# Both local attentions with merged weight products per head, and softmax weights applied to rows of x

### What is the reference?

```
def _mha(x, wqs, wks, wvs, pw, pb, g, b):
    q = jnp.einsum('mld,hdk->mhlk', x, wqs)        # 16 heads, d = 128, k = 64
    k = jnp.einsum('mld,hdk->mhlk', x, wks)
    v = jnp.einsum('mld,hdv->mhlv', x, wvs)
    scores = jnp.einsum('mhqk,mhsk->mhqs', q, k) / jnp.sqrt(jnp.asarray(dk, x.dtype))
    attn = jax.nn.softmax(scores, axis=-1)
    out = jnp.einsum('mhqs,mhsv->mhqv', attn, v) - v
    m, h, l, dv = out.shape
    out = out.transpose(0, 2, 1, 3).reshape(m, l, h * dv)
    out = out @ pw + pb
    return _layernorm(out + x, g, b)
...
x = enc_input.reshape(-1, nl, d)                   # windows of nl = 32 rows
x = _mha(x, la_wqs, la_wks, la_wvs, la_pw, la_pb, la_g, la_b)
x = _ffn(x, lf_w1, lf_b1, lf_w2, lf_b2, lf_g, lf_b)
x = x.reshape(b, l // nl, nl, d).transpose(0, 2, 1, 3).reshape(-1, l // nl, d)
x = _mha(x, sa_wqs, sa_wks, sa_wvs, sa_pw, sa_pb, sa_g, sa_b)   # across the 64 windows
x = _ffn(x, pf_w1, pf_b1, pf_w2, pf_b2, pf_g, pf_b)
```

### What was edited?

Instead of q and k, the kernel forms Wq Wk^T and Wv Wo once per head on the chip (`merge_products`: 24 transposes, then 32 products of 64 rows, in ten steps that ScalarE copies out), once within the fill of the first attention and once beside the reordering of the second. Each tile then takes 16 products of 128x128 for y = x Wq Wk^T; the scores are made with the keys on the partitions, 4 products of 512 columns (8 in a step of the across pass), and turned back by a VectorE transpose ahead of the softmax; there are no values and no band: the weights, transposed, multiply the rows of x in E itself, 4 products of 32 rows and 512 columns (8), and the output projection has 16 products of 128 rows in place of 8. In the across pass y is made for the query rows alone, the scaling of the weights moves from VectorE to GpSimd, and the separate copy of the query rows goes. The raw weights of the first attention are loaded during the global attention. The order of the FP4 work among the slots shifts.

The core of the diff. Save at the buffers of the first attention, removed lines are left out here, since they stand in the code above; added lines and context are word for word.

```diff
+            for to, src in later:
+                sp.dma_start(to, src).then_inc(later_in, 16)
...
+MERGE_TURNS, MERGE_STEPS = 6, 10
+def merge_products(nc, pe, w, turned, banks, ident, merge_ps, merge_sb):
+    for s in range(MERGE_TURNS):
+        if s >= 4:
+            pe.wait_ge(merge_sb, s - 3)
+        for i in range(4):
+            n = 4 * s + i
+            raw = w["wqk"][:, n * P:(n + 1) * P] if n < 2 * HP else w["wv"][:, (n - 2 * HP) * P:(n - 2 * HP + 1) * P]
+            last = nc.tensor.transpose(banks[:, s % 4, i * P:(i + 1) * P], raw, ident[:, :])
+        last.then_inc(merge_ps, 1)
+    for s in range(MERGE_TURNS, MERGE_STEPS):
+        pe.wait_ge(merge_sb, max(s - 1, MERGE_TURNS))
+        for i in range(4):
+            at = (s - MERGE_TURNS) % 2 * 4 + i
+            for r in range(2):
+                rows = slice(64 * r, 64 * r + 64)
+                if s < MERGE_TURNS + 2:
+                    left, right = turned[rows, at, :], turned[rows, HP + at, :]
+                else:
+                    left, right = turned[rows, 2 * HP + at, :], w["wo"][rows, at, :]
+                last = nc.tensor.matmul(banks[:, s % 2 * 2 + r, i * P:(i + 1) * P], left, right, start=True, stop=True)
+        last.then_inc(merge_ps, 1)
+def merge_copy(w, turned, banks, s):
+    if s < MERGE_TURNS:
+        return turned[:, 4 * s:4 * s + 4, :].rearrange("p a n -> p (a n)"), banks[:, s % 4, :]
+    at = (s - MERGE_TURNS) % 2 * 4
+    merged = w["qk"] if s < MERGE_TURNS + 2 else w["vo"]
+    to = merged[:, :, :].rearrange("p (r i) n -> p r (i n)", r=2)[:, :, at * P:(at + 4) * P]
+    return to, banks[:, s % 2 * 2:s % 2 * 2 + 2, :]
...
-        xs = k.sb("xs", [P, 2, P])
-        qT = k.sb("qT", [P, HP, P])
-        kT = k.sb("kT", [P, HP, P])
-        v = k.sb("v", [P, 4, INNER])
+        xs = k.sb("xs", [P, 3, P])
+        yT = k.sb("yT", [P, H, P])
         z, pr, pn = k.sb("z", [P, H * W]), k.sb("pr", [P, H * W]), k.sb("pn", [P, H * W])
-        pT = k.sb("pT", [P, H, W])
-        band = k.sb("band", [P, H, P])
-        oT = k.sb("oT", [P, HP, P])
+        pT = k.sb("pT", [P, H * W])
+        zT = k.sb("zT", [P, 2, H, P])
+        turned_w = zT[:, :, :, :].rearrange("p a h n -> p (a h) n")
         mx, sm, rs = k.sb("mx", [P, H]), k.sb("sm", [P, H]), k.sb("rs", [P, H])
-        pt = k.ps("pt", [P, 2, 512])
-        pS = k.ps("pS", [P, 2, 512])
-        pO = k.ps("pO", [P, 2, 512])
+        p4 = k.ps("p4", [P, WPT, 512])
+        pS = k.ps("pS", [P, 512])
+        pX = k.ps("pX", [P, 512])
...
             def features(t, c):
                 if c == 0:
                     pe.wait_ge(x_s, upto(t))
                     if t == 0:
+                        pe.wait_ge(merge_sb, MERGE_STEPS)
+                pe.wait_ge(t_sb, upto(t - 1, 4, c - 3))
+                pe.wait_ge(o_sb, upto(t - 2, 2, c // 2 - 1))
                 for i in range(4):
+                    last = nc.tensor.matmul(p4[:, c, i * P:(i + 1) * P], w["qk"][:, 4 * c + i, :], xs[:, t % 3, :],
                                             start=True, stop=True)
                 last.then_inc(t_ps, 1)
             def scores(t):
                 pe.wait_ge(t_sb, upto(t, 4))
+                pe.wait_ge(s_T, upto(t - 1))
+                for q in range(WPT):
+                    lo = W * q
+                    last = nc.tensor.matmul(pS[lo:lo + W, :], xs[:, t % 3, lo:lo + W], yT[:, :, lo:lo + W],
+                                            start=True, stop=True, skip_group_check=True)
                 last.then_inc(scored, 1)
             def attend(t):
+                pe.wait_ge(p_T, upto(t))
+                pe.wait_ge(t_sb, upto(min(t + 1, NT - 1), 4))
+                pe.wait_ge(o_sb, upto(t - 1, 2))
+                for q in range(WPT):
+                    lo = W * q
+                    last = nc.tensor.matmul(p4[:, q, :], E[lo:lo + W, t, :], pT[lo:lo + W, :], start=True, stop=True)
                 last.then_inc(o_ps, 1)
+            def project(t, last_turn):
+                pe.wait_ge(o_sb, upto(t, 2))
+                pe.wait_ge(x_s, upto(min(last_turn, NT - 1)))
                 pe.wait_ge(y_sb, upto(t - 1))
+                for i in range(H):
+                    last = nc.tensor.matmul(y_bank, zT[:, t % 2, i, :], w["vo"][:, i, :], start=(i == 0), stop=(i == H - 1))
                 last.then_inc(y_ps, 1)
...
             for t, even, odd in slots():
+                one, two, three = (has(t - i, NT) for i in range(1, 4))
                 if one:
                     features(t - 1, 0)
                     features(t - 1, 1)
                 if has(odd, NCH):
+                    turn_x(odd)
                 if one:
                     features(t - 1, 2)
+                if has(odd, NCH):
+                    gates(odd)
+                if one:
                     features(t - 1, 3)
                 if has(odd, NCH):
                     ups(odd)
+                if odd == 0:
+                    merge_products(nc, pe, w, turned_w, p4, const["ident"], merge_ps, merge_sb)
+                if odd < 0 and has(t + 1, NT):
+                    x_transpose(t + 1, t - 4)
+                if one:
+                    scores(t - 1)
+                if two:
+                    attend(t - 2)
+                if three:
+                    project(t - 3, t + 1 if odd < 0 else t)
+                if odd >= 0 and has(t + 1, NT):
+                    x_transpose(t + 1, t - 3)
                 if has(even - 1, NCH):
                     turns(even - 1)
                     downs(even - 1)
...
             def probabilities(t):
                 act.wait_ge(shifted, upto(t))
                 act.wait_ge(scaled, upto(t - 1))
                 nc.scalar.activation(pr[:, :], z[:, :], ACT.Exp, scale=1.0 / 8.0).then_inc(exped, 1)
+            def o_copy(t, half):
                 act.wait_ge(o_ps, upto(t))
+                act.wait_ge(y_ps, upto(t - 2))
+                nc.scalar.copy(zT[:, t % 2, :, 2 * W * half:2 * W * half + 2 * W].rearrange("p h (w q) -> p h w q", q=W),
+                               p4[:, 2 * half:2 * half + 2, :].rearrange("p w (h q) -> p h w q", q=W)).then_inc(o_sb, 1)
...
             def maximum(t):
                 dve.wait_ge(scored, upto(t))
+                dve.wait_ge(exped, upto(t - 1))
+                nc.vector.transpose(z[:, :], pS[:, :]).then_inc(s_T, 1)
                 dve.drain()
+                nc.vector.tensor_reduce(mx[:, :], heads(z[:, :]), AX.X, ALU.max)
+                dve.drain()
+                nc.vector.tensor_tensor(out=heads(z[:, :]), in0=heads(z[:, :]), in1=bcast(mx[:, :], W),
+                                        op=ALU.subtract).then_inc(shifted, 1)
...
+def across_pass(nc, E, w, const, prefetch):
     NS, G = NT // 2, 4
+    W, KB = W32, 2
     with ExitStack() as ctx:
         k = Kit(nc, ctx, "C_b_")
+        xs = k.sb("xs", [P, 2, KB, P])
+        yT = k.sb("yT", [P, H, P])
+        z, pr, pn = (k.sb(n, [P, KB, H, W]) for n in ("z", "pr", "pn"))
+        pT = k.sb("pT", [P, KB, H, W])
+        zT = k.sb("zT", [P, H, P])
         mx, sm, rs = k.sb("mx", [P, H]), k.sb("sm", [P, H]), k.sb("rs", [P, H])
+        p4 = k.ps("p4", [P, G, 512])
+        pS = k.ps("pS", [P, KB, 512])
+        pX, pY = k.ps("pX", [P, 512]), k.ps("pY", [P, 512])
...
             def features(s, c):
                 if c == 0:
                     pe.wait_ge(x_s, upto(s))
+                pe.wait_ge(t_sb, upto(s - 1, 4, c - 3))
+                pe.wait_ge(o_sb, upto(s - 3, 2, c // 2 - 1))
                 for i in range(4):
+                    last = nc.tensor.matmul(p4[:, c, i * P:(i + 1) * P], w["qk"][:, 4 * c + i, :], xs[:, s % 2, 0, :],
+                                            start=True, stop=True)
                 last.then_inc(t_ps, 1)
             def scores(s):
+                pe.wait_ge(t_sb, upto(s, 4))
+                pe.wait_ge(s_T, upto(s - 1))
+                for b in range(KB):
                     for g in range(G):
+                        lo = W * g
+                        last = nc.tensor.matmul(pS[lo:lo + W, b, :], xs[:, s % 2, b, lo:lo + W], yT[:, :, lo:lo + W],
+                                                start=True, stop=True, skip_group_check=True)
                 last.then_inc(scored, 1)
             def attend(s):
+                pe.wait_ge(p_T, upto(s))
+                pe.wait_ge(t_sb, upto(min(s + 2, NS - 1), 4))
+                pe.wait_ge(o_sb, upto(s - 1, 2))
+                for b in range(KB):
+                    for g in range(G):
+                        lo = W * g
+                        last = nc.tensor.matmul(p4[:, g, :], E[lo:lo + W, KB * s + b, :],
+                                                pT[lo:lo + W, b, :, :].rearrange("p h w -> p (h w)"),
+                                                start=(b == 0), stop=(b == KB - 1))
                 last.then_inc(o_ps, 1)
             def project(s):
+                pe.wait_ge(o_sb, upto(s, 2))
```

(167 more changed lines are left out.)

326 lines of the change are left out of this document (66 added, 260 removed).

### Where does the old version spend its time?

How to read it: one execution, slowest core, us unless ns; L and a number is a source line. 1 busy time by engine, 2 the same in 40 slices (tenths; PEclk the granted TensorE clock), 3 DMA queues, 4 the chain that set the end, 5 groups by cost and what they waited for, 6 DMA issues and landing times. The chain is left out here.

```text
span 1899.5 us, 52156 instructions; the slowest of 8 cores (1889.7 to 1899.5 us)
## 1 busy us (share of the span) xinstructions
PE 1628.8 (86%) x21213; PEld 951.9 (50%) x21213; DVE 1405.0 (74%) x2238; ACT 1441.1 (76%) x2735; POOL 611.4 (32%) x988
## 2 busy tenths in 40 slices
PE   4699999999999984688986589846999999999986
PEld 2122222222222232576775467633676777777765
DVE  5899999999999836767643535527777878878873
ACT  3289999999999983476754357724898989989986
POOL 1011111111111101122222300016777777768762
PEclk8599999999999996898998889978999999999998
DMA  7100010010000005000002210002011101010000
GB/s 199 48 1 2 2 36 2 2 36 2 2 1 2 2 1 142 6 2 2 2 2 48 56 20 2 2 20 59 2 38 25 38 24 38 24 38 25 2 2 9
DMA packets 61246, 45.85 MB, mean 24 GB/s; under 512 B 26180, under 2 KB 56328, under 8 KB 60240
## 3 DMA queue, kind: packets, MB, share of 16 engines
q1 hardware_dynamic: 59424, 41.72, 8.4%
q10 hardware_dynamic: 1584, 0.79, 0.1%
HBM read 34.31 MB, written 8.19 MB: 22 GB/s over the span
## 5 line engine op out<-in xcount | busy, mean ns | idle before, releaser
L870 DVE TENSOR_REDUCE fa_mxb<-fa_pM 128x2 f32<-128x1024 f32 x512 | 587.7, 1217 | 17.3 <-PE fa_pM L750 17.3
L858 ACT ACTIVATE fa_pexp<-fa_pS 128x512 f32<-128x512 f32 x1024 | 542.9, 597 | 35.1 <-PE fa_pS L788 20.9
L800 PE MATMUL fa_pO<-fa_pexp,A_vst 128*32 128x256 f32 x4096 | 331.3, 392 | 7.9 <-ACT fa_oS L850 5.8
L750 PE MATMUL fa_pM<-A_kst,A_qst 51*128 51x512 bf16 x1024 | 256.9, 396 | 31.0 <-DVE fa_mxb L870 19.0
L788 PE MATMUL fa_pS<-A_qst,A_kst 51*128 51x512 bf16 x1024 | 277.5, 386 | 1.7 <-ACT A_qst L838 1.7
L689 POOL CAST fa_mpart<-fa_mx 128x4 bf16<-128x4 f32 x64 | 12.4, 194 | 519.4 <-DVE fa_mx L874 519.4
L788 PEld LDWEIGHTS fa_pS<-A_qst,A_kst 51*128 51x128 bf16 x1024 | 69.1, 93 | 218.9 <-ACT fa_pexp L858 173.2
L2411 POOL TENSOR_TENSOR D_qc<-D_qc,D_qs 128x256 f32<-128x256 f32 x256 | 177.8, 727 | 2.6 <-DVE D_ss L2313 2.5
L800 PEld LDWEIGHTS fa_pO<-fa_pexp,A_vst 128*32 128x32 f32 x4096 | 84.2, 108 | 177.9 <-issue 115.7
L2038 PE MATMUL D_pj<-D_wqk,D_xs 128*128 128x512 f32 x256 | 139.0, 632 | 4.6 <-DVE D_xs L2300 2.5
L2446 POOL TENSOR_TENSOR D_qn<-D_qc,D_rn 128x512 f32<-128x512 f32 x128 | 129.5, 1043 | 0.2 <-POOL D_qc L2411 0.2
(11 more groups left out here) (297 smaller groups left out, 3299.3 us busy)
## 6 DMA issues: line engine op xcount, KB each, us to landing
stack_parts<-A_parts SPq DMA_DIRECT2D x24, 256.0 KB, 4.8
D_wqk<-L_ffn_Wqkv SPq DMA_DIRECT2D x6, 1024.0 KB, 6.3
D_wv<-L_ffn_Wqkv SPq DMA_DIRECT2D x6, 512.0 KB, 6.6
D_wo<-L_ffn_Wo SPq DMA_DIRECT2D x6, 512.0 KB, 4.0
A_qst<-stack_parts SPq DMA_DIRECT2D x12, 192.0 KB
A_kst<-stack_parts SPq DMA_DIRECT2D x12, 192.0 KB
D_w<-L_ffn_W SPq DMA_DIRECT2D x6, 341.0 KB
reorder<-Y SPq DMA_DIRECT2D x8, 128.0 KB, 1.8
```

Of the source, the lines that this page charges most:

```text
L750: last = nc.tensor.matmul(pair_bank(i)[:, r, :], qst[rows, gi % 2, jj, q0:q0 + P], kst[rows, gi % 2, jj, kb * 512:(kb + 1) * 512], start=T ...
L800: last = nc.tensor.matmul(pO[32 * j:32 * j + 32, cols], vst[:, n // NQ % 2, kt, j, :], pe_[:, kt % 2, j, cols], start=(kt == 0 and half == ...
L858: nc.scalar.activation(pe_[:, kt % 2, j, :], score_bank(place["scores", n, kt, j]), ACT.Exp, scale=float(HD0) ** -0.5).then_inc(e_sb, 1)
L870: nc.vector.tensor_reduce(mxb[:, qt, 2 * jj:2 * jj + 2, kb], pair_bank(i), AX.X, ALU.max).then_inc(max_sb, 1)
```

### How long did it take before?

| | us |
|---|---|
| median of 3 runs (lowest to highest) | 1916.27 (1913.84 to 1919.83) |
| span of the profiled execution, slowest core | 1899.5 |
| fill: first work to the first scores of the first local attention | 720 to 782 |
| first scores to last scores of the first local attention (16 tiles) | 782.1 to 1011.6 |
| ReLU pass | 1030 to 1079 |
| reordering through DRAM, no engine busy | 1079 to 1094 |
| across pass | 1094 to 1245 |
| its first to its last scores (8 steps) | 1108.3 to 1221.4 |

### What happened to the run time?

| | before | after |
|---|---|---|
| median time, us (lowest to highest, 4 runs each) | 1915.05 (1910.17 to 1919.83) | 1862.27 (1858.23 to 1878.36) |
| span of the profiled execution, slowest core | 1899.5 | 1856.4 |

A forecast was written before the change was run, and what follows sets the result against it. PE was taken to bound both attentions, so only its sum counted: net 10 us off the first attention and 20 to 22 off the across pass, together 32 us off, giving 1884 us, range 1853 to 1910.

The forecast's parts named there:

- PE bounds both attentions; ScalarE wasn't the limit, so only PE's sum counts: Both attentions: PE busy 190.4 of 225 us and 128.1 of 151, so ScalarE's lost band and value copies count nothing.
- The sum of PE's groups there, 20 us less: Across pass: PE groups fall from 129 us to 109; net gain 20 to 22 us.
- That narrow products run side by side: Scores and weights times x, both attentions: 128 narrow 512-column products per group overlap, 21 us in the first attention.
- The forecast's own price for this case: Narrow products not side by side: groups up to 79 us instead of 21, about 2040 us; slower overall given 0.09.
- The longer VectorE and GpSimd chain hides: Across pass: transpose, reduce, subtract, sums, scaling, transpose hide behind the next step's features and projection, about 8 us of PE.
- First attention, 10 us forecast: First attention: PE's sum falls from 190.3 to 168 us over 16 tiles; some comes back, net 10 us.
- the forecast's 0.5 us per tile: First attention: scores wait for the last copy of y with little PE work between, about 0.5 us per tile.
- The 5 us for the merge in the fill: First attention's fill: lengthened by some 5 us, as the merge's 10 steps sit in PE's and ScalarE's order.
- The merge hides in the reordering: Ahead of the across pass: the second merge hides in the 15 us of reordering.

The follow-up runs named there:

- the two halves of the change: Changed kernel with the first attention as before (across pass alone new): ratio 0.9756; with the across pass as before (first attention alone new): 0.9941; both against the kernel before.

### Why was the prediction right in direction and too small in size?

The forecast was 1884 us, 32 below the median known then, with a range of 1853 to 1910; measured were 1862.27 us, 53 less than before. By the traces of core 1 the across pass with its beginning gave 44.5 us where 20 to 22 were forecast, and the first attention 6.9 where 10 were. What was missing in the across pass is about 12 us of PE work, 6 us of PE's idle time and 8.5 us in the pass's beginning (the three overlap by a few us). The faults lay in these steps:

- **"PE bounds both attentions; ScalarE wasn't the limit, so only PE's sum counts": wrong for ScalarE.** In the across pass of the old kernel PE was 103.1 of 113.0 us busy, but on ScalarE a string of band and value copies (2.50, 1.07 and 2.49 us in each step) ran beside PE's values and scores. PE waited for it 1.0 us in a middle step and 7.7 us at the end of the pass, 14.9 us in all; that wait stood in the trace of the kernel before. With six of eight band copies left out and PE's work unchanged, the stage was 14.6 us shorter. With three quarters of the values' columns left out and ScalarE's work unchanged, the steps were together 10.1 us longer, not 17 shorter. The forecast was spared most of this fault by luck: the change takes away ScalarE's string too, for another reason, so what the fault left out is a gain (PE's idle time in the steps fell from 9.9 to 3.8 us) and not a loss.
- **The main cause of the outcome** is the across pass: put into the old kernel alone it gave 46.4 of the 53.8 us (by the ratios of the timed runs). Its step fell from 16.1 to 11.0 us (113.0 and 77.0 over 7 steps), since PE loses the values and the key features of half of the rows while the narrow products that come in run side by side (busy time -29.9 us), and ScalarE's string goes in the same change (ScalarE 85.1 to 34.5 us, PE's idle time -6.1). That the string would have held most of PE's gain back is concluded from the run with the cut values; the change with the string kept wasn't run.
- **The sum of PE's groups there, 20 us less, was mis-sized.** The new scores and the products of weights and rows were put at 21 us each, by doubling a price of the global attention, 0.081 us for a product of 256 columns. They took 16.7 and 16.0, the features 31.0 in place of 34.6, the projection 33.5 in place of 32.4: in all 97 us where 109 were forecast, so 32 us less than the 129 before, not 20. Twice the columns was not twice the time: such a product of 256 columns lasts 392 ns in the global attention, one of 512 columns 613 to 643 ns here, 1.6 times as long, and in both places nearly five records overlap. In a middle step 16 such instructions took 1.93 us, 0.12 each, against 0.45 for a full-width one of as many columns (four in 1.81 us in the old kernel). The Trainium skill, "TensorEngine Tiling (Array Packing)", section Theoretical Speedup, puts a dimension of 32 or less at up to 4 times; the trace agrees, at 3.7.
- **That narrow products run side by side: right,** and it was the term on which the sign hung. With all row tiles on the same 32 rows the group took 84.1 us in place of 16.0, and the kernel 1923.76 us, slower than before. The forecast's own price for this case was added up too low: four groups at 79 us in place of 21 are 232 us more, not some 150.
- **"The longer VectorE and GpSimd chain hides": right in the across pass.** PE waits 2.9 us in the whole pass for transposed weights, in two places. In the first attention it waits 7.5 us for them, 4.7 of it once, behind the last scores.
- **First attention, 10 us forecast: near in size** (11.2 us alone by the ratio, and 13.0 - 7.8 + 1.7 = 6.9 us on core 1), **partly by luck.** Features and projection kept to the sum (65.1 and 63.3 us against 63.4 and 62.8), scores and weights-times-rows were 17.0 and 19.2 where 21 were set; PE now waits 8.3 us for the last copy of y, the forecast's 0.5 us per tile. The 5 us for the merge in the fill did not show: the first scores start 1.7 us earlier, which is within the 3 us by which traces of the same code differ there. In their place the tail grew by 7.8 us, which the forecast left out: the last tiles wait for their transposed weights, and each has twice the output projection behind it. The two faults nearly cancel.
- **"The merge hides in the reordering": nearly (it costs 0.6 to 2.2 us), and it gave something that no step of the forecast had.** The across pass began with PE after 15 idle us, at a granted clock of 0.62 with 24 feature products before the first scores, 14.0 us; now the merge runs ahead of it, the clock is 1.00 and 16 products are needed: 5.5 us. Without the merge it is 8.6 us at a clock of 0.57, so of the 8.5 us some 5 come with the fewer products and 3 with the clock.
- **Nothing was forecast for the rotary layers,** which are unchanged. They took 15 us longer on core 1 at a lower granted clock. What that takes from the timed 53 us isn't measured; the two halves of the change, in whose traces it is absent, gained 4 us more together than the whole.

### What carries over to other kernels?

An engine that is 91% busy may still share its path with another: list what runs beside the work to be removed, up to the instruction where both strings meet, and ask which ends there once one is gone. Here work taken from PE alone, where ScalarE's string ended last, was worth nothing and cost time through the clock; work taken from both in the same stretch paid. Size a narrow product by one of the same number of columns, not by doubling a shorter one, and check that its tiles lie in different row or column groups.

### What did the runs show of the hardware?

- Idle gaps cost twice. With the values cut, PE idled 3.4 us per step (123.1 less 99.6 us over 7) in place of 1.4, and the granted clock of the stretch fell from 1.00 to 0.88. The products behind the gap ran mostly at the lower level of 1.2 GHz (0.56 granted over the 3.40 us that they took in place of 2.08), and the 2.1 us behind them were granted 1.00 again.
- A busy PE can be granted less as well: with four products after each other on the same 32 rows, 97% busy, the stretch was granted 0.75. In a middle step PE had no gap, yet the clock was 1.00 in the first half of these 8.4 us, 0.67 in the second and 0.50, the level of 1.2 GHz, beside the scores behind them, which took 3.64 us for 16 in place of 1.92. The cause wasn't tried.
- In the changed kernel's profile six of eight cores were granted less at the start of the rotary layers, while core 6 was not. Core 1, then core 6, same stretch:

```profile
1235.00:1380.00 145.00, 135.71 (x1736) 94.43 (x1736) 103.23 (x174) 102.49 (x185) 101.59 (x128) 0.81 0.10 30
...
1235.00:1380.00 145.00, 131.41 (x1961) 92.49 (x1961) 112.58 (x194) 113.47 (x208) 112.69 (x143) 0.98 0.11 35
```

  The projections took 568.6 us on core 1 and 550.9 on core 6. On core 1 the clock is 0.81 in each 5 us from 1240 to 1395 us, which is neither level (1.2 and 2.4 GHz, 0.50 and 1.00) nor a wandering mean of them. No other trace shows it: not that of the kernel before, nor those of either half of the change, of the kernel without the second merge and of the other experiments. But the changed kernel was traced once, in a session of its own, so that the chip may have a part in it. All four of its timed executions have cores with a mean clock of 0.93 or less beside others of 0.95; the kernel before has cores of 0.93 too, in an execution without a trace. The Trainium skill, "TensorE: Matmul & The Clock Gate", Part 1, tells of a peak-current limiter that takes a whole die to 13/16 of the clock (81.2%) once three of its cores run dense matmuls, for as long as the load lasts. The level agrees; here cores 4 and 5 had it and 6 and 7 of the same die had not, and it ended after some 155 us although PE stayed busy (4.8 to 5.0 of every 5 us around its end). What sets it off stays open.
